# Loading all masks ahead of batch 0 and branching on the mask flag one period earlier in a gated cross-attention block

### Which function is being tuned?

```python
def _L0_xattn_ref(q, k, v, mask, Wq, bq, Wo, bo):
    qh = _split_heads(q @ Wq.T + bq)
    kh = _split_heads(k @ Wq.T + bq)
    vh = _split_heads(v @ Wq.T + bq)
    scores = jnp.einsum('bhqd,bhkd->bhqk', qh, kh) / jnp.sqrt(jnp.float32(DK))
    scores = jnp.where(mask == 0, jnp.float32(-1000000000.0), scores)
    p_attn = jax.nn.softmax(scores, axis=-1)
    x = jnp.einsum('bhqk,bhkd->bhqd', p_attn, vh)
    x = x.transpose(0, 2, 1, 3).reshape(q.shape[0], -1, H * DK)
    return x @ Wo.T + bo

x = x + jnp.tanh(g_xattn[0]) * _L0_xattn_ref(_layernorm(x), ctx_1024, ctx_1024, mask, Wq, bq, Wo, bo)
x = x + jnp.tanh(g_ffn[0]) * _L0_ffn_ref(_layernorm(x), rhs)
```

### What was edited?

Masks 1 to 3 are all issued in period -1; before, mask 1 was issued there and masks 2 and 3 in period 0. The penalties, column sums and minima of all four masks and the flag fall into period 0, and the branch stands ahead of period 1 instead of period 2. Nothing else differs.

```diff
-        ONCE_JOBS = {(0, 0): [("f0", 0)], (0, 8): [("f1", 0)], (1, 3): [("f2", 0)],
-                     (1, 6): [("f3", 0)], (-2, 0): [("rt", 0)], (-2, 7): [("sc", 0)]}
+        ONCE_JOBS = {(0, 0): [("f0", 0)], (0, 4): [("f1", 0)], (0, 7): [("f2", 0)],
+                     (0, 10): [("f3", 0)], (-2, 0): [("rt", 0)], (-2, 7): [("sc", 0)]}
...
-        PENALTY_UNITS = ((-2, 8), (0, 5), (0, 11), (1, 3))
-        MASK_LOADS = {(-1): (1,), 0: (2, 3)}
-        MIN_UNITS = ((0, 1), (0, 9), (1, 4), (1, 7))
+        PENALTY_UNITS = ((-2, 8), (0, 2), (0, 5), (0, 8))
+        MASK_LOADS = {-1: (1, 2, 3)}
+        MIN_UNITS = ((0, 1), (0, 6), (0, 9), (0, 11))
         WEIGHT_UNIT, ROWS_UNIT, SCALE_UNIT = (-3, 7), (-2, 1), (-2, 7)
-        FIRST_BRANCHED = 2
+        FIRST_BRANCHED = 1
```

### Where does the old version spend its time?

One profiled execution on the slowest core, in us unless ns is written; L12 is line 12 of the kernel. 1 busy time (PEld: TensorE's weight loads), 2 busy tenths in 40 slices (PEclk: granted clock), 3 DMA queues, 4 the chain that ended last, 5 costly groups with the idle time before them and its releaser, 6 DMA issues.

```text
span 295.6 us, 9761 instructions
## 1 busy us (share of the span) xinstructions
PE 273.5 (93%) x3303; PEld 199.5 (67%) x3303; DVE 232.1 (79%) x799; ACT 189.8 (64%) x459; POOL 173.8 (59%) x425
## 2 busy tenths in 40 slices
PE   8597989699999999999999999999999999998882
PEld 7364655466777777777777777777777777666661
DVE  4649675457798989898989898989899888988363
ACT  9634558435767677676767676767676767576610
POOL 2566643333776767676767676767685867534241
PEclk9869999869999999999999999999999999999997
DMA  6767774953445454445545455464635543400001
GB/s 214 178 157 215 201 183 127 232 119 74 129 113 174 118 164 133 142 130 142 143 130 158 129 147 150 118 174 108 190 105 137 158 108 108 135 4 3 17 18 35
DMA packets 37538, 38.61 MB, mean 131 GB/s; under 512 B 17280, under 2 KB 35056, under 8 KB 37488
## 3 DMA queue, kind: packets, MB, share of 16 engines
q1 hardware_dynamic: 37488, 37.97, 48.0%
HBM read 11.57 MB, written 1.84 MB: 45 GB/s over the span
## 4 chain that ended last, share of the span: by engine, by line
PE 63%; issue 9%; DMA 8%; DVE 6%; POOL 6%; SPq 4%; ACT 2%; POOLq 0%; DVEq 0%; ACTq 0%
PE job_ps L365 21%; PE rows_ps L365 12%; PE o_ps L365 11%; PE st_ps L365 10%; PE job_ps L378 4%; DMA q_stack<-m_t 3%; DVE masked_scores L769 3%; DMA mask_sb<-mask_in 2%; SPq L290 2%; DMA bo_row<-bo_in 2%; PE job_ps L406 2%; PE job_ps L399 1%; POOL final L1098 1%; PE job_ps L433 1%; PE job_ps L385 1%
## 5 line engine op out<-in xcount | busy, mean ns | idle before, releaser
L769 DVE CUSTOM_DVE_ANT_0 masked_scores<-rows_ps,penalty 112x375 bf16<-112x375 f32 x256 | 131.3, 543 | 30.8 <-PE rows_ps L365 30.4
L595 ACT ACTIVATE p_t<-st_ps 128x448 f32<-128x448 f32 (+1 forms) x192 | 103.6, 542 | 40.0 <-PE st_ps L365 39.6
L365 PE MATMUL rows_ps<-k_stack,q_stack 96*112 96x375 bf16 x256 | 76.8, 340 | 4.2 <-DVE row_max L769 3.8
L365 PEld LDWEIGHTS st_ps<-q_stack,k_stack 99*128 99x128 bf16 x768 | 57.2, 99 | 23.3 <-issue 4.5
L365 PE MATMUL st_ps<-q_stack,k_stack 99*128 99x112 bf16 x768 | 69.7, 213 | 1.7 <-DMA q_stack<-m_t 0.8
L365 PE MATMUL o_ps<-p_t,v_ones 128*17 128x112 f32 x1512 | 49.8, 263 | 0.0
L365 PE MATMUL job_ps<-ctx_sb,wq_sb 128*128 128x375 f32 x128 | 48.7, 505 | 0.4 <-DVE scale_row L942 0.4
L365 PEld LDWEIGHTS rows_ps<-k_stack,q_stack 96*112 96x112 bf16 x256 | 29.3, 129 | 22.9 <-issue 9.3
L365 PEld LDWEIGHTS o_ps<-p_t,v_ones 128*17 128x17 f32 x1512 | 33.3, 97 | 11.3 <-issue 6.9
L1023 POOL TENSOR_TENSOR k_part<-k_rest,k_part 128x375 bf16<-128x375 f32 x32 | 28.6, 893 | 20.5 <-DVE k_part L778 16.6
L603 ACT ACTIVATE k<-job_ps,bq_sb 128x375 f32<-128x375 f32 x32 | 18.3, 573 | 28.2 <-PE job_ps L365 28.1
(11 more groups left out here) (110 smaller groups left out, 411.3 us busy)
## 6 DMA issues: line engine op xcount, KB each, us to landing
k_stack<-k_part SPq DMA_DIRECT2D x96, 192.0 KB, 2.9
ctx_sb<-ctx_t_in SPq DMA_DIRECT2D x16, 375.0 KB, 3.4
q_stack<-q_part SPq DMA_DIRECT2D x96, 56.0 KB, 2.4
mask_sb<-mask_in SPq DMA_DIRECT2D x4, 656.2 KB, 8.3
x_sb<-x_in SPq DMA_DIRECT2D x8, 224.0 KB, 3.6
out_dram<-final SPq DMA_DIRECT2D x7, 224.0 KB, 3.3
q_stack<-m_t SPq DMA_DIRECT2D x32, 5.2 KB
wq_sb<-wq_t_in SPq DMA_DIRECT2D x1, 256.0 KB, 2.8
```

Of the source, the lines that this page charges most:

```text
L365: return nc.tensor.matmul(out_, lhs_t, rhs, start=start, stop=stop, skip_group_check=True)
L595: nc.scalar.activation(p_t[0:CHUNK[c], n % NP_, :], st_ps[n % NT][0:CHUNK[c], 0:G * S], ACT.Exp).then_inc(s_p, 1)
L769: nc.vector.tensor_tensor_reduce(out=masked_scores[:, r % NR, :], in0=rows_ps[r % NR][0:S, 0:KEYS], in1=penalty[:, b, 0:KEYS], scale=1.0, ...
```

### How long did it take before?

| | us |
|---|---|
| time, median of 3 runs | 297.19 (296.97 to 297.9) |
| time of the profiled execution | 297.4 |
| its span | 295.6 |
| busy: TensorE, VectorE, ScalarE, GpSimd | 273.5, 232.1, 189.8, 173.8 |

### What happened to the run time?

The kernel now needs 1.3% more time.

| | before | after |
|---|---|---|
| time, median of 6 runs, us | 297.08 (294.03 to 297.9) | 300.1 (298.42 to 302.1) |
| ratio | | 1.013, 95% interval 1.0087 to 1.0172 |
| profiled execution: time, span, us | 297.4, 295.6 | 300.81, 299.0 |

The change made the kernel 1.3% slower (0.9 to 1.7%), where a gain of 1.0 us was forecast.

A forecast was written before the change was run, and what follows sets the result against it. The prediction took TensorE as the bounding engine up to the end of period 1. Removed 7.2 us (2.6 + 2.3 + 2.3) against added 6.2 (4.5, 1.0, 0.7) gave 1.0 us gained, 296.2 us; range 293.2 to 299.4.

The forecast's parts named there:

- later stop for a mask: TensorE's stop of 2.55 us at 57.48 us, while VectorE waits at the third penalty for its mask; 2.6 us removed.
- low clock behind it, removed: TensorE's lowered granted clock between the stop at 57.48 us and 64.17 us; an estimated 2.3 us removed.
- 12 penalty products: TensorE products from 64.17 us that go with the branch one period earlier; 2.3 us removed.
- longer stop for the maximum rows: At 42 us TensorE stops 4.5 us longer, because masks 2 and 3 enter the queue ahead of the maximum rows.
- open branch: Flag ready only after period 0's last row maximum; a minimum, two short steps and the branch add 0.7 us unhidden.
- What goes away: The removed side: later mask stop 2.6, its low clock 2.3 and 12 penalty products 2.3, together 7.2 us.
- The clock behind it: Clock drop after the longer stop at 42 us, counted at 1.0 us added, with VectorE nearly as late.
- The strongest way to the other side: Slower case: rows behind all three masks, 4.5 + 2.3 clock + 2.0 branch against 7.2 removed, 298.8 us; slower's chance 0.34.
- The way to the other end: Faster case: the small transfer passes the masks, the stop stays near 1 us, about 293 us; faster's chance 0.46.

### Why was the prediction wrong?

The main cause of the slowdown is the place of masks 2 and 3: 1.34 MB issued ahead of the 5.2 KB of maximum rows, a transfer that TensorE needs. This small transfer took 10.70 instead of 4.11 us, TensorE stood 6.24 us and then ran at half clock. With the loads moved early and nothing else changed, the kernel before went from 297.1 to 299.2 us. With the same masks issued right behind the small transfer in the changed kernel (and nothing waiting for them until the flag) it took 293.4 us instead of 300.1. By the Trainium skill (DMA: Bandwidth & Descriptors, Queues, rings and completion order) each DMA engine takes up the descriptors of a ring in order; the runs agree, with 10.70 us behind the masks and under 4.4 us ahead of them.

The forecast had this mechanism and named it, but the sum came out as 1.0 us gained, because what was added was sized at 6.2 us and measured 11.8:

| term | forecast, us | measured, us |
|---|---|---|
| later stop for a mask, removed | 2.6 | 2.55 |
| low clock behind it, removed | 2.3 | 2.9 |
| 12 penalty products, removed | 2.3 | 2.3 (12 x 0.19) |
| longer stop for the maximum rows | 4.5 | 5.7 (6.24 - 0.51) |
| low clock behind it | 1.0 | 1.5 (3.53 us for work that took 2.02 before) |
| stop behind a minimum in period 0 | none | 1.5 |
| second low clock, behind that | none | 1.65 (3.79 us for work that took 2.14 with the branch put back) |
| open branch | 0.7 | 1.47 |

Removed 7.7, added 11.8: 4.1 us lost, against 4.3 between the same two projections of the traces before and after. Small waits that come and go are not listed. The measured terms are those of one trace of each kernel; the medians lie 3.0 us apart.

Two steps failed. The forecast said that the column sums of masks 2 and 3 only move, and counted nothing for the crowding of period 0; the stop and the slow stretch behind it measured 3.2 us. The delay of the rows with its low clock was sized at 5.5 us and measured 7.2.

- **What goes away: right.** With masks 2 and 3 not loaded at all and everything else as before, the kernel took 292.4 us, 4.6 less than before; the forecast had 2.6 + 2.3 = 4.9 for this.
- **The stop for the maximum rows: mechanism right, size too small.** The step that failed takes the full rate as 230 / 0.93 = 247 GB/s, 1.31 MB, and lets 0.8 us of the masks fit into gaps. The masks are 1.34 MB: the profile's 656 KB are of 1024 bytes, and without the two loads the bytes moved fall from 38.61 to 37.27 MB. With the engines full, from 38 to 48 us, the trace shows 210 to 243 GB/s in stretches of 2 us, 228 on average, and no gap. At that rate 1.34 MB take 5.9 us. The rows landed 6.6 us later; in the two other traces with the masks ahead of them in SyncE's queue they took 10.05 and 9.93 us, 5.9 and 5.8 us more than before. TensorE came to the stop 0.9 us later than before, because a column sum now runs ahead of it, and so the stop grew by 5.7 us only.
- **The clock behind it: sized at 1.0 us on the ground that VectorE would be late too.** VectorE was not: it stood 6.06 us as well, waiting for TensorE. TensorE worked 3.5 us at 1.2 GHz, a loss of 1.5.
- **The crowded period 0: missing from the sum.** A column sum (one row of 375 sums over a mask's penalties) holds one of the two job banks of the kernel until VectorE has taken its minimum, and VectorE reaches the minimum only behind a penalty of 0.94 us and the row maxima. The job on TensorE that needed that bank next therefore waited 1.50 us in the changed kernel, and as long with the branch put back or without masks 2 and 3. With the masks loaded early but the penalties, sums and minima left in their old places, no such stop appears. In the changed kernel the clock fell again behind it: a projection took 2.69 us instead of 1.49 and the column sum 1.23 instead of 0.80. That this stop brought the clock down is argued from their order in time alone.
- **The branch: seen, sized at half.** 1.47 us instead of 0.7. TensorE ran out of work at 64.54, the flag was done at 64.71, and the first product behind the branch started at 66.02: only 0.2 us of the gap lie ahead of the flag, 1.3 us behind it. With the branch one period later the flag is long ready and no gap shows. The early branch so gives back 1.47 of the 2.3 us that the 12 products save, and with the branch put back the kernel took 299.65 us against 300.1: no difference that can be measured.
- **The strongest way to the other side: it was the outcome in kind.** It put the late rows, 2.3 us of clock and 2 us of branch at 298.8 us; measured were 300.1. Its clock and its branch were above what they measured (1.5 and 1.47), its stop below (4.5 for 5.7), and the crowding was missing here too; the range ended at 299.4. The way to the other end does not follow from its own terms: 7.2 us removed against 0.5 for a stop of 1 us and 0.7 for the branch give 291.2, not 293 us.

What stays open is the second loss of clock. The 1.5 to 1.65 us stop behind the minimum stands in five of the traces, and the clock fell behind it in two of them (the changed kernel, and the one without masks 2 and 3). The kernel without masks 2 and 3 took 290.39 us once and 295.63 to 296.64 three times; its trace is of one of the three, so whether the fall makes this difference is not shown.

### What carries over to other kernels?

Before a bulk load is moved earlier, look which small transfers are issued behind it and when their data is needed: here their delay was about the bulk's bytes over the rate of full engines, and it cost nearly in full because the waiting engine was the one that bounds. The same load issued right behind the small transfer can be free, where nothing waits for it soon. A flag that is read by a branch wants to be finished well ahead of it; work moved earlier to reach the branch sooner competes for the same banks and the same engine in the period that it moves into.

### What did the runs show of the hardware?

- A queue of its own did not free the small transfer. Issued by ScalarE at 38.11 us, while SyncE's masks were in flight, the 5.2 KB took 8.76 us, against 10.70 in SyncE's queue behind them and under 4.4 ahead of them. The Trainium skill (DMA: Bandwidth & Descriptors, Queues, rings and completion order) says that an engine goes round between its queues packet by packet, by which the rows could have passed most of the masks; the run does not show that. The same section says that the write that signals completion lands only after every earlier write of that engine, across its queues; that would fit, but no run here separates the two.
- A late flag left TensorE idle for 1.33 to 1.63 us at the branch in four traces (1.47 in the changed kernel, 1.63 without masks 2 and 3, 1.33 with the rows on another queue and with the masks behind them). In all four TensorE ran out of work only 0.2 us ahead of the flag, and 1.2 to 1.5 us passed from the end of the flag to the first product. With the flag ready early nothing showed.
- The clock fell behind stops of very different length: to 0.50 in each of the five traces with a stop of 2.55 to 6.51 us between the marks, and behind a stop of 1.5 us in two traces of four. The loss in the work that followed did not grow with the stop: 2.9 us behind 2.55, 1.5 behind 6.24, 1.65 behind 1.50.
